# The low parts of the projection weights: from VectorE to GpSimd

### What is the reference?

```python
cat = jnp.concatenate([core, xout], axis=-1)          # 2048 tokens x 4096
catq = _div_clamp_fp8(cat, proj_smooth)               # clip to +-448, round to fp8
return jnp.einsum('bsi,oi->bso', catq, wproj) * (proj_in_scale * proj_w_scale)
...
x = _layernorm(x + _L0_xattn_ref(x, ctx_2048, ...), axis=-1)
```

### What was edited?

The subtraction that makes the low part of a weight block is issued by GpSimd and no longer by DVE. GpSimd makes all 32 of them in a row, each as soon as ScalarE has made the high part, before it turns to the norms. Buffers, semaphores and the order on ScalarE, TensorE and the DMA queue stay.

```diff
         @block.gpsimd
         def _(pool):
+            def low(k):
+                pool.wait_ge(hi_ready, k + 1)
+                nc.gpsimd.tensor_tensor(w_lo[:, k, :], raw[:, k % NR, :], f32(w_hi[:, k, :]), ALU.subtract
+                                        ).then_inc(w_ready, 1)
+
             nc.gpsimd.memset(half[:, :], -0.5).then_inc(half_ready, 1)
             pool.wait_ge(half_ready, 1)
+            for k in range(CATB):
+                low(k)
             for t in range(TILES):
...
         @block.vector
...
-            def low(k):
-                dve.wait_ge(hi_ready, k + 1)
-                nc.vector.tensor_tensor(w_lo[:, k, :], raw[:, k % NR, :], f32(w_hi[:, k, :]), ALU.subtract
-                                        ).then_inc(w_ready, 1)
-
...
             clip(0)
-            low(0)
             for s in range(ITEMS):
                 if s + 1 < ITEMS:
                     clip(s + 1)
                 from_power(s)
-                if s + 1 < CATB:
-                    low(s + 1)
```

### Where does the old version spend its time?

The page is one execution under the profiler, slowest core; times in us unless marked ns, Lnnn a source line. Parts: engine busy times, 40 slices in busy tenths (PEclk is TensorE's granted clock), DMA queues, the critical chain, the costliest instruction groups (busy, mean ns, idle before and its releaser), DMA issues. The chain is left out here.

```text
span 2996.0 us, 45750 instructions
## 1 busy us (share of the span) xinstructions
PE 2528.6 (84%) x15656; PEld 2124.6 (71%) x15672; DVE 1920.5 (64%) x3277; ACT 1558.5 (52%) x3866; POOL 1043.8 (35%) x1085
## 2 busy tenths in 40 slices
PE   4777751089999999999999879966888879999998
PEld 3455531079999998888888768855777758888886
DVE  4777758767878877776766679755767741212232
ACT  1777757557777776676766644213555521212111
POOL 1222212156666666555655400421233311111111
PEclk7788775589999999999999989987999979999999
DMA  2001125664434443343333044431122031213212
GB/s 91 26 32 42 32 79 197 222 213 124 145 115 138 127 129 123 115 123 110 101 99 99 17 146 133 114 120 50 54 60 72 16 132 57 99 56 112 72 57 85
DMA packets 205305, 294.36 MB, mean 98 GB/s; under 512 B 45264, under 2 KB 136016, under 8 KB 196816
## 3 DMA queue, kind: packets, MB, share of 16 engines
q1 hardware_dynamic: 205104, 291.77, 30.2%
HBM read 228.68 MB, written 63.05 MB: 97 GB/s over the span
## 5 line engine op out<-in xcount | busy, mean ns | idle before, releaser
L1214 PE MATMUL at_pq_ps<-pw_w_hi,at_xq 128*128 128x512 f32 x512 | 215.3, 420 | 62.3 <-DMA at_xq<-xs 54.4
L2465 POOL TENSOR_TENSOR s_a_r<-s_a_f,s_a_r 128x512 fp32r<-128x512 f32 x64 | 82.5, 1290 | 459.0 <-ACT s_a_r L2544 459.0
L1383 ACT ACTIVATE at_e<-at_s_ps,at_nmax 128x256 f32<-128x256 f32 x512 | 236.6, 488 | 1.2 <-DVE at_nmax L1550 1.2
L2627 DVE TENSOR_TENSOR s_a_f<-s_g_s,s_u_ps 128x512 f32<-128x512 f32 x64 | 44.0, 688 | 286.2 <-PE s_u_ps L2496 264.0
L1393 ACT CAST at_pT_hi<-at_pT_ps 128x1024 fp32r<-128x1024 f32 x128 | 130.0, 1015 | 183.6 <-PE at_pT_ps L1297 183.6
L1443 POOL TENSOR_TENSOR at_q_rs<-at_q_var,at_half 128x4 f32<-128x4 f32 x128 | 128.6, 1004 | 250.7 <-DVE at_q_var L1506 250.7
L1550 DVE TENSOR_REDUCE at_nmax<-at_s_ps 128x4 f32<-128x1024 f32 x128 | 156.8, 1225 | 88.6 <-PE at_s_ps L1280 83.1
L1214 PE MATMUL at_pq_ps<-pw_w_lo,at_xq 128*128 128x512 f32 x512 | 205.2, 401 | 0.0
L1450 POOL TENSOR_TENSOR at_k_rs<-at_k_var,at_half 128x2 f32<-128x2 f32 x128 | 145.7, 1138 | 158.3 <-DVE at_k_var L1513 158.3
L2485 PE MATMUL s_g_ps<-ff_xT,s_w 128*128 128x512 f32 x768 | 192.0, 399 | 9.5 <-DVE s_w L2555 9.5
L2496 PE MATMUL s_u_ps<-ff_xT,s_w 128*128 128x512 f32 x768 | 189.1, 395 | 0.0
(11 more groups left out here) (298 smaller groups left out, 7840.7 us busy)
## 6 DMA issues: line engine op xcount, KB each, us to landing
at_xkv<-xs SPq DMA_DIRECT2D x64, 1024.0 KB, 5.0
at_xq<-xs SPq DMA_DIRECT2D x64, 512.0 KB, 3.8
ff_xT<-xnT SPq DMA_DIRECT2D x32, 1024.0 KB, 7.3
xs<-qi_xo SPq DMA_DIRECT2D x32, 512.0 KB, 4.3
cat<-at_cat SPq DMA_DIRECT2D x128, 128.0 KB, 1.8
s_yb<-cat SPq DMA_DIRECT2D x64, 256.0 KB, 2.9
s_raw<-in_wproj SPq DMA_DIRECT2D x32, 256.0 KB, 3.3
xnT<-s_xT SPq DMA_DIRECT2D x16, 512.0 KB, 3.9
```

The source lines that it names most:

```text
L1214: last = nc.tensor.matmul(pq_ps[j][:, :], xq[d % NX][:, k, tok], w[:, par, k, 0:QC], start=(k == 0 and y == 0), stop=(k == KB - 1 and y == 1))
L1383: last = nc.scalar.activation(e[u][:, i, :], s_ps[:, i, :], ACT.Exp, bias=nmax[u][:, i:i + 1], accum_out=den[u][:, i:i + 1])
```

### How long did it take before?

| | before |
|---|---|
| median of 3 runs | 2998.39 us (2994.71 to 2999.29) |
| profiled execution, its own time | 2997.77 us |
| its span in the trace | 2996.0 us |
| busy over the span: PE, DVE, ACT, POOL | 2528.6, 1920.5, 1558.5, 1043.8 us |
| stage 3 in the trace, first matmul to last item's matmuls | about 1747 to 1990 us |
| 1800 to 1830 us: PE, DVE, ACT, POOL busy | 30.00, 30.00, 14.78, 0.00 us |
| 1900 to 1930 us: PE, DVE, ACT, POOL busy | 30.00, 22.87, 8.13, 13.23 us |

### What was predicted before the run?

The prediction took TensorE to set the first phase's pace, with DVE's stock of blocks capped before the first residual; only the earlier start counted: 2998.4 - 0.6 = 2997.8 us, range 2993.5 to 3002.0.

### What happened to the run time?

New time over old: 1.0037, so close to no change.

| | before | changed |
|---|---|---|
| median of 6 runs | 2996.62 us (2994.71 to 3002.48) | 3009.16 us (3005.95 to 3010.69) |
| ratio to before, 95% interval | | 1.0037 (1.0024 to 1.005) |
| profiled execution, its own time | 2997.77 us | 3010.69 us |
| its span in the trace | 2996.0 us | 3008.9 us |

What follows compares the result with a forecast made beforehand.

Steps and rivals of the forecast that it cites:

- TensorE sets the pace of the first phase: First phase: TensorE takes 3.62 us per block of 16 matmuls, DVE 3.21 us, so DVE's load is not the limit.
- DVE's block falls to 2.6 us: First phase: taking the 0.68 us subtraction out shortens DVE's block by 0.60 us, to about 2.6 us.
- GpSimd's low parts come in time: First phase: GpSimd idles and its subtraction takes 1.29 us, well under TensorE's 3.62 us per block.
- A faster DVE only waits longer for TensorE before the first residual: Before the second phase's fifth block: DVE's 4.0 us wait grows by some 10 us; later waits in that phase stay.
- What is left is the start: Start of the first phase: TensorE's first matmul comes about 0.6 us earlier and all that follows shifts by that much.
- The other side: First phase: GpSimd holds up DVE 1.29 us per block, giving 3.90 us, about 3007 us total; slower by over 0.2%: 0.07.
- A smaller hold-up disappears in the slack of 1.0 us per block: First phase: a hold-up of DVE below the full 1.29 us per block disappears in a slack of 1.0 us per block.

### Why was the prediction wrong?

The main cause: in this stage GpSimd's subtraction and DVE's operations run one after the other, not side by side. A block on DVE grew from 3.21 to 3.83 us where it should have shrunk to 2.6 us, the stage's last matmul ended 13.6 us later, and the kernel took 12.5 us more (ratio 1.0037, interval 1.0024 to 1.005). With GpSimd making one low part and no more, the time was 2993.66 us against 2995.24 us before, no measurable difference; with an extra subtraction on GpSimd in the old kernel, for which nobody waits, it was 3017.59 us, 22.4 us more.

Point by point:

- *TensorE sets the pace of the first phase, 3.62 us per block against 3.21 us on DVE.* Right for the first phase of the kernel before. But it is not TensorE that sets the end of the stage: the last matmul ends 6.4 us after DVE starts its last rounding, before the change and after it.
- *DVE's block falls to 2.6 us, because the subtraction leaves it.* Wrong, and this is the step that failed: the prediction took GpSimd's idle time as free. With the subtraction gone from both engines for all blocks but the first, DVE's block took 2.73 us, a little more than forecast; with the subtraction on GpSimd it took 3.83 us. So 1.10 us of GpSimd's 1.26 to 1.29 us landed on DVE, which had saved 0.48 us (3.21 - 2.73).
- *GpSimd's low parts come in time.* Right: in the changed kernel each low part was done 3.3 us or more before the quantised block that it is multiplied with. An extra subtraction that delivers nothing cost even more (22.4 us), so late low parts are not the cause.
- *A faster DVE only waits longer for TensorE before the first residual.* Right, and shown: with 31 subtractions left out, the wait there grew from 4.0 to 8.6 us, and the time didn't move measurably. The prediction left out a second cap, the ring of eight buffers: from the 25th block on DVE waited for a free one as well, 10.5 us in all.
- *What is left is the start, 0.6 us earlier, because the first quantised block no longer stands behind a subtraction.* Not seen, though it was the whole forecast gain: in the changed kernel that block was done 9.3 us into the stage and not 8.4, and with only the first low part made by GpSimd 8.5 us. There DVE waited 1.87 us for the second block's load, and its clip then met the subtraction.
- *The other side: GpSimd holds DVE up for 1.29 us per block, DVE's block is 0.28 us over TensorE's, 32 blocks cost 9 us, about 3007 us.* The mechanism was the right one, with a chance of 0.07 far too low for it, and the price was reckoned against the wrong yardstick. That its 9 us come near the measured 12.5 us is partly luck: with the measured block of 3.83 us the same rule, 0.21 us over TensorE's in 32 blocks, gives 6.7 us, half of the 13.6 us that the stage lost.
- *A smaller hold-up disappears in the slack of 1.0 us per block.* Wrong. The slack isn't the distance to TensorE's pace. From its first residual on, early in the second phase, DVE never waits for TensorE; it is held only by ScalarE (25 to 27 us in twelve places) and two loads. The stock of finished blocks from the first phase is what TensorE lives on there. So all of DVE's time in the first phase counts to the end, but for the 4.0 us that it waited for TensorE before the first residual: over 32 blocks that is a slack of 0.13 us per block.

By that yardstick the sums come out. Changed kernel: DVE finishes block 32 after 126.8 us and not 107.4, 19.3 us later (differences are taken before rounding); less 4.0 us makes 15.3 us at the first residual, and 13.6 us at the last matmul, since the second phase was 1.6 us shorter. With the extra subtraction: 26.8 us later at block 32, less 4.0 us makes 22.7 us, and the last matmul ends 22.7 us later.

The wait that stands out in the changed profile, 8.35 us of TensorE between the phases, is not the loss. Taking the first residual three items earlier took the wait down to 0.17 us, and the time stayed (3007.99 us): TensorE then waited in the blocks behind it, and DVE's last rounding started at the same time, 258.2 us into the stage against 258.4.

The hold-up could have been read before the change. In its first stage the old kernel clips in place in the same way, on half the columns, and three of these clips start during a GpSimd subtraction. They take 4.01 us, and those without GpSimd about 0.28 us. GpSimd and then VectorE; the last row meets no GpSimd operation:

```profile
498.56 4.50 POOL L949 TENSOR_TENSOR qi_c_lo<-qi_craw,qi_c_hi 128x2048 f32<-128x2048 f32 x1 [1.93 <-ACT qi_c_hi L999]
...
499.20 4.01 DVE L1031 TENSOR_SCALAR qi_yb<-qi_yb 128x512 bf16<-128x512 bf16 x1 [4.53 <-ACT qi_yb L986]
...
504.33 0.28 DVE L1031 TENSOR_SCALAR qi_yb<-qi_yb 128x512 bf16<-128x512 bf16 x1
```

In the attention stage of the old kernel DVE also splits weights, reading two tiles from SBUF, sometimes beside GpSimd and sometimes not. Its timeline, GpSimd and then VectorE; the last row meets no GpSimd operation:

```profile
1045.26 1.46 POOL L816 TENSOR_TENSOR pw_raw<-pw_raw,pw_w_means 128x768 f32<-128x768 f32 x1
...
1044.88 1.22 DVE L1573 TENSOR_TENSOR at_pT_lo<-at_pT_ps,at_pT_hi 128x1024 fp32r<-128x1024 f32 x1 [0.36 <-ACT at_pT_hi L1393]
1046.02 1.26 DVE L834 SCALAR_TENSOR_TENSOR pw_w_lo<-pw_raw,pw_w_scale,pw_w_hi 128x512 fp32r<-128x512 f32 x1
...
1062.31 0.74 DVE L834 SCALAR_TENSOR_TENSOR pw_w_lo<-pw_raw,pw_w_scale,pw_w_hi 128x512 fp32r<-128x512 f32 x1
```

The same line takes 0.74 us alone and 1.26 us when it starts during GpSimd's operation (which ends at 1046.72). The row above it, with one input in PSUM, runs beside GpSimd at its usual 1.22 us. All three operations of the projection's block are of the kinds that wait in these rows: two read two SBUF tiles, and the third is a clip.

The Trainium skill has the rule in "SBUF — State Buffer", section "Who interferes with whom": a VectorE operation with two SBUF inputs contends with a GpSimd operation that reads SBUF, so does one of VectorE's two-port modes (tensor_scalar can enter one, when its operands allow it), the one that starts first has the shared ports for its whole length, and VectorE operations with at most one SBUF input outside those modes don't contend. By that rule of the Trainium skill the block would be, as an estimate, the sum of both engines' work, 2.73 + 1.26 = 3.99 us. The trace agrees in the main: the block took 3.83 us, so 1.10 us of the 1.26 landed on DVE.

### What carries over to other kernels?

Before work goes from VectorE to an idle GpSimd, look in the trace for the same kinds of VectorE operations with and without a GpSimd operation beside them; if they take longer beside it, add both engines' times instead of counting the move as a gain. Measure an engine's slack to the next place where it must catch up, over all stages that live on its stock, and not by the other engine's pace in the stage of the change. A large new wait in a profile can be the place where a delay comes to light: move it, and see whether the end moves.

### What did the runs show that was not expected?

- The cost does not sit on a fixed operation. In the changed kernel the clip paid (1.52 us and not 0.42); with the clip left out the roundings paid (2.20 to 2.32 us and not 1.22); with the extra subtraction in the old kernel the clip took 1.26 us.
- The duration that the profile gives contains the wait for the other engine, on both sides: the subtraction, 1.26 us where GpSimd makes only one, shows as 1.86 us in most blocks. The two spans overlap in the timeline although the work does not, and DVE shows as busy for 29.72 of 30 us in the windows view of the changed kernel (1800 to 1830 us), so neither view calls it a wait:

```profile
1800.00:1830.00 30.00, 30.00 (x128) 23.11 (x126) 29.72 (x24) 12.54 (x16) 14.29 (x9) 1.00 0.42 137
```
